# Attention and feed-forward block: where two groups' inverse softmax sums are computed

## The chip, the cores and the metric

The kernel runs on all 8 cores of one Trainium2 chip. Each core takes one of 8 sequences (512 tokens, 128 channels) through the whole block, and no core waits for another. The metric is the device time of the slowest core in microseconds. Three runs of the kernel before took 93.24, 93.27 and 93.38 us, median 93.27.

## What is computed

For each sequence: a layer norm, an attention over 16 heads of 8 channels with a relative position bias and without a mask, a residual, a second layer norm, a gated feed-forward with a token shift, and a residual.

```python
scores = jnp.einsum('bhqd,bhkd->bhqk', q, k) / np.sqrt(HEAD_DIM)
attn = jax.nn.softmax(scores + bias[None], axis=-1)
out = jnp.einsum('bhqk,bhkd->bhqd', attn, v)
out = out.transpose(0, 2, 1, 3).reshape(Bx, Lx, C)
return jnp.einsum('blc,dc->bld', out, wo) + bo
...
x = x + attention(layernorm(x))
x = x + ffn(layernorm(x))        # sigmoid(xr W_r) * (relu(xk W_k)^2 W_v)
```

The inverse sums of the title are the reciprocals of the softmax's denominators, one for each query and head.

## The kernel before

The scores are made twice. The first time (`max_scores`, L569) they are there only to find each query's maximum: 64 tiles of 128 queries by 512 keys, one for each of 16 heads and 4 blocks of queries. VectorE adds the position bias and takes the maximum of a tile (`maximum`, L1036) out of one of two PSUM banks (`ps_max`), so TensorE's tile n waits until VectorE is done with tile n - 2 (L566). The second time (`exp_scores`, L622 and L629) the scores are made transposed, with the maximum already subtracted through extra rows of the stacked queries (the shift rows), and ScalarE takes their exponential (L842) in 32 units. Between the two lies a way for each pair of heads: GpSimd splits the maxima into bf16 parts (`split_shift`, L1237), TensorE transposes them (L587 or L599), and they reach the query stack either by a copy (L831 and L1106, pairs 0, 1 and 7) or by a copy and a DMA that SP issues (L825, L465, pairs 2 to 6).

The heads form four groups of four. `p_v` (L657) multiplies a group's probabilities by the values and by a column of ones, so that the denominators come out as one row for each head. Groups 0 to 2 gather in `ps_out`, and are then copied to `o_t` (ScalarE at L939 for groups 0 and 1, VectorE at L1110 for group 2). VectorE then takes three steps for a group: `transpose_sums` (L1045) turns blocks of 32 so that the sums lie in a column, `invert_sums` (L1052) takes the reciprocal, `spread_inverse` (L1057) turns the reciprocals back, spread over the rows of a head. The three work in one set of buffers (`sums_t`, `inverse_t`, `inverse_wide`). GpSimd multiplies `o_t` by the result (`multiply_inverse`, L1253), which counts up `o_normed`. Group 3 is done at the end, by VectorE alone.

The order of each engine is written out by hand in ticks: tick t stands for maximum tile t, and ticks 64 to 81 have no tile. Each engine's program walks the ticks by itself; ticks of two engines meet only through semaphores. From tick 30 on, an exponential unit starts every second tick, on the even ones. The products of group 0 stand in the odd ticks 25 to 37, of group 1 in 41 to 53, of group 2 in 57 to 69; the first of each takes all 512 queries, the others a half. A group is copied one tick after its last product, and its three steps follow two, three and four ticks after the copy: ticks 40 to 42, 56 to 58 and 72 to 74, each behind the maximum tile of that tick if there is one. On GpSimd, `multiply_inverse` stands behind the splits of pair 4, pair 6 and pair 7.

TensorE projects the groups through `wo_pad` (`project_groups`, L667). In tick 74 it does so for groups 0 and 1, behind this wait and ahead of the scores of unit 30:

```python
if e == EXP_UNITS - 2:
    pe.wait_ge(shift_placed, 2 * len(DIRECT_PAIRS))
    pe.wait_ge(wo_loaded, 16)
    pe.wait_ge(o_normed, LAST - 1)
    project_groups(0, range(LAST - 1))
```

Behind the ticks it waits for all three groups (L783) and projects the rest.

Of the kernel before, what the change touches and what calls it, by code (L numbers as in the profile page):

```python
# [121 lines left out]
MAX_TICKS = PAIRS * TILES  # L122
# [2 lines left out]
FIRST_LOADED = 2  # L125
FIRST_EXPS = (11, 13, 15, 17, 20, 22, 24, 27)
EXP_UNITS = PAIRS * NB


SELECT_TICK, V_TICK, PROJ_BIAS_TICK = 2, 6, 10  # L130
# [7 lines left out]
LAST = GROUPS - 1  # L138
# [68 lines left out]
def attention_ffn_program(nc, x, weights, wo_padded, columns, bo_row, rel_bias, onehot, fconst, bconst, qconst,  # L207
                          select_bits, y):
    ctx = ExitStack()
    with ctx:  # L210
# [6 lines left out]
        def sem(name):  # L217
            return ctx.enter_context(nc.semaphore(name))
# [76 lines left out]
        def bits(rows, first, count):  # L295
            return bc_bits[rows, first:first + count].bitcast(BF16)
# [52 lines left out]
        inverse_spread, o_copied, o_normed = sem("inverse_spread"), sem("o_copied"), sem("o_normed")  # L349
# [12 lines left out]
        def shift_pair_at(t):  # L362

            for p in range(PAIRS):
                if t == TILES * (p + 1) - 1 + (SHIFT_LAG if p in DIRECT_PAIRS else LOADED_LAG):
                    return p
            return None

        def exp_unit_at(t):

            if t in FIRST_EXPS:
                return FIRST_EXPS.index(t)
            e, odd = divmod(t - TILES - EXP_LAG, 2)
            return e if not odd and len(FIRST_EXPS) <= e < EXP_UNITS else None

        def pv_unit_at(t):


            e, odd = divmod(t - 1 - TILES - EXP_LAG, 2)
            for g in range(GROUPS):  # L380
                units = LAST_PV_UNITS if g == LAST else PV_UNITS
                if not odd and e - 2 * NB * g in units:
                    return g, units.index(e - 2 * NB * g)
            return None

        def normed_group_at(t, lag):

            pv = pv_unit_at(t - lag)
            return pv[0] if pv is not None and pv[0] != LAST and pv[1] == len(PV_STEPS) - 1 else None

        def max_tile(n):

            return n // TILES, n % TILES // 2, n % 2
# [19 lines left out]
        def direct_bank(p, a):  # L413

            return ((ps_exp[0][:, 0, :], ps_exp[0][:, 1, :]), (ps_out, ps_misc), ps_max)[DIRECT_PAIRS.index(p)][a]
# [111 lines left out]
        def _(pe):  # L527
# [135 lines left out]
            def project_groups(half, groups):  # L663

                for n, blk in enumerate(half_blocks(half)):
                    for g in groups:
                        mm = pe.matmul(proj_banks(half)[:, n, 0:DIM], o_t[g][:, blk * P:(blk + 1) * P],  # L667
                                       wo_pad[:, g, :], start=g == 0, stop=g == LAST)
                return mm
# [51 lines left out]
            for t in range(TICKS):  # L721
# [41 lines left out]
                e = exp_unit_at(t)  # L763
                if e == EXP_UNITS - 2:

# [19 lines left out]

            pe.wait_ge(exped, EXP_UNITS)
            project_groups(1, range(LAST))
# [31 lines left out]
        def _(act):  # L819
            def copy_shift(p):  # L820
                act.wait_ge(shift_transposed, p - FIRST_LOADED + 1)
                if p >= FIRST_LOADED + 2:

                    act.wait_ge(shift_loaded[p % 2], 16 * ((p - FIRST_LOADED) // 2))
                nc.scalar.activation(shift_rows[p % 2][:, :], ps_misc[0:4 * NB, 0:P],  # L825
                                     ACT.Copy).then_inc(shift_copied, 1)

            def place_shift(p):
                for a in range(2):
                    act.wait_ge(rows_transposed, 2 * DIRECT_PAIRS.index(p) + a + 1)  # L830
                    nc.scalar.activation(q_stack[SHIFT_ROW:SHIFT_ROW + SHIFTS, 2 * p + a, :],  # L831
                                         direct_bank(p, a)[SHIFT_ROW:SHIFT_ROW + SHIFTS, :],
                                         ACT.Copy).then_inc(shift_placed, 1)

            def exponentials(e):
                p, kb = e // NB, e % NB
                g = p // 2
                if g >= 2 and e % (2 * NB) == 0:

                    act.wait_ge(pv_done, len(PV_STEPS) * (g - 1))  # L840
                act.wait_ge(exp_scored, e + 1)
                nc.scalar.activation(probs[g % 2][:, p % 2, :, kb, :], ps_exp[e % 2][:, :, :],  # L842
                                     ACT.Exp).then_inc(exped, 1)
# [74 lines left out]
            for t in range(TICKS):  # L918
                if t % TILES == 0 and t < MAX_TICKS:
                    p = t // TILES  # L920
                    nc.scalar.activation(k_stack[MAX_ROWS:EXP_ROWS, p, :], bits(slice(MAX_ROWS, EXP_ROWS), BC_KEYS, LEN),  # L921
                                         ACT.Copy, scale=k_scale[MAX_ROWS:EXP_ROWS, p:p + 1]).then_inc(k_const_ready, 1)
                p = shift_pair_at(t)
                if p in DIRECT_PAIRS[:-1]:
                    place_shift(p)
                elif p is not None and p != DIRECT_PAIRS[-1]:
                    copy_shift(p)
                if t == V_TICKS[-1]:
                    act.wait_ge(v_projected, 1)
                    act.wait_ge(v_filled, 1)  # L930
                    nc.scalar.activation(v_sb[:, :, :, 0:HD], ps_out[:, :].rearrange("p (n h d) -> p n h d", n=NB, h=HEADS),
                                         ACT.Copy).then_inc(v_ready, 1)
                if t == PROJ_BIAS_TICK:
                    act.wait_ge(proj_bias_done, 1)
                    nc.scalar.activation(proj_bias[:, :], ps_misc[:, 0:DIM], ACT.Copy).then_inc(proj_bias_ready, 1)
                g = normed_group_at(t, 1)
                if g is not None and g != LAST - 1:
                    act.wait_ge(pv_done, len(PV_STEPS) * (g + 1))
                    nc.scalar.activation(o_t[g][:, :], ps_out[:, :], ACT.Copy).then_inc(o_copied, 1)  # L939
                e = exp_unit_at(t - 1)  # L940
                if e is not None:
                    exponentials(e)
# [24 lines left out]
        def _(dve):  # L967
# [92 lines left out]
            steps = (transpose_sums, invert_sums, spread_inverse)  # L1060
# [27 lines left out]
            for a in range(2):  # L1088
                nc.vector.tensor_copy(q_stack[0:MAX_ROWS, a, 0:P], ps_exp[a][0:MAX_ROWS, 0, 0:P]
                                      ).then_inc(first_q_stacked, 1)  # L1090

            _, first, end = PIECES[-1]
            dve.wait_ge(qk_less, len(PIECES))
            nc.vector.tensor_copy(parts[:, 0, 1, first:end], qk_f[:, 0, first:end]).then_inc(qk_mid, 1)
            low_part(len(PIECES) - 1)

            for t in range(TICKS):
                if t < MAX_TICKS:
                    maximum(t)


                if shift_pair_at(t) == DIRECT_PAIRS[-1]:
                    p = DIRECT_PAIRS[-1]
                    for a in range(2):
                        dve.wait_ge(rows_transposed, 2 * DIRECT_PAIRS.index(p) + a + 1)
                        nc.vector.tensor_copy(q_stack[SHIFT_ROW:SHIFT_ROW + SHIFTS, 2 * p + a, :],  # L1106
                                              direct_bank(p, a)[SHIFT_ROW:SHIFT_ROW + SHIFTS, :]).then_inc(shift_placed, 1)
                if normed_group_at(t, 1) == LAST - 1:
                    dve.wait_ge(pv_done, PV_BEFORE_LAST)
                    nc.vector.tensor_copy(o_t[LAST - 1][:, :], ps_out[:, :]).then_inc(o_copied, 1)  # L1110

                for n, step in enumerate(steps):
                    g = normed_group_at(t, 3 + n)
                    if g is not None:
                        if n == 0:
                            dve.wait_ge(o_copied, g + 1)
                        elif n == 2 and g > 0:

                            dve.wait_ge(o_normed, g)
                        step(0, 1, g)  # L1120


            dve.wait_ge(o_normed, LAST)
# [47 lines left out]
        def _(pool):  # L1171
# [79 lines left out]
            def multiply_inverse(g):  # L1251
                pool.wait_ge(inverse_spread, g + 1)
                nc.gpsimd.tensor_tensor(o_t[g][:, :], o_t[g][:, :], inverse_wide[:, :], ALU.mult).then_inc(o_normed, 1)  # L1253
# [8 lines left out]
            for p in range(1, PAIRS):  # L1262
                split_shift(p)
                if p == 3:
                    prepare_ffn_weights()
                if p % 2 == 0 and p >= 4:
                    multiply_inverse(p // 2 - 2)
            multiply_inverse(LAST - 1)


# [32 lines left out]
```

## Time and profile before

The profiled execution took 93.27 us. Its span, from the first to the last instruction, is 91.1 us on the slowest core (core 6); the other cores' spans are 90.1 to 91.0 us.

| engine | busy us | share of the span | instructions |
|---|---|---|---|
| TensorE, matmuls | 82.4 | 91% | 1232 |
| TensorE, weight loads | 48.3 | 53% | 1232 |
| VectorE | 70.8 | 78% | 212 |
| ScalarE | 59.0 | 65% | 92 |
| GpSimd | 28.0 | 31% | 59 |

Weight loads run beside matmuls. A matmul's end in the record is modelled and reaches into the next one, so starts are what to compare. A maximum tile is two records, the pass over the tile and the short reading of its maximum. Rows of a timeline merge neighbours of one kind ("x4"); the bracket behind a row tells how long its engine had been idle and what ended that. All rows read below are of the slowest core unless their group names another. Granted clock 1.00 is TensorE's upper level, 2.4 GHz, and 0.50 the lower, 1.2 GHz.

### The profile page before, as it was taken

How to read it: one execution, taken by the hardware profiler on the slowest of the kernel's cores; microseconds unless marked ns; L12 is line 12 of the kernel's file. 1: busy time of each engine (PE TensorE's matmuls, PEld its weight loads, DVE VectorE, ACT ScalarE, POOL GpSimd, SP SyncE). 2: the span in 40 equal slices, each digit the busy share in tenths (PEclk: the TensorE clock that was granted, in tenths of full speed). 3: DMA queues.
4: the chain of work that ended last, by engine and by line, in shares of the span. 5: the costliest groups of instructions: out<-in, count | busy, mean ns of one | idle time of the engine just before them, and what ended most of it. 6: DMA issues, size and time to landing. Idle time of an engine off the chain costs nothing.

```text
span 91.0 us, 3020 instructions; the slowest of 8 cores (90.1 to 91.1 us)
## 1 busy us (share of the span) xinstructions
PE 82.4 (91%) x1232; PEld 48.3 (53%) x1232; DVE 70.8 (78%) x212; ACT 59.0 (65%) x92; POOL 28.0 (31%) x59
## 2 busy tenths in 40 slices
PE   5984999999998999599998999998999999999930
PEld 2333643445534435287534676444684897855920
DVE  4988489997799998779999989999656405885760
ACT  0757854475689985379895598975769670058710
POOL 7998979961411010045013110105100410000000
PEclk9999999999999999999999999999999999999999
DMA  2840868414799769640362620000000000000003
GB/s 59 214 84 12 89 172 148 107 29 111 57 152 314 146 160 276 119 79 11 90 43 29 121 23 2 0 7 5 7 0 0 7 0 0 0 0 0 7 0 115
DMA packets 8828, 6.36 MB, mean 70 GB/s; under 512 B 2765, under 2 KB 8654, under 8 KB 8814
## 3 DMA queue, kind: packets, MB, share of 16 engines
q1 hardware_dynamic: 8478, 5.97, 32.3%
q10 hardware_dynamic: 336, 0.20, 0.8%
q8 instruction: 10, 0.16, 0.8%
q14 instruction: 4, 0.03, 0.2%
HBM read 4.66 MB, written 1.48 MB: 68 GB/s over the span
## 4 chain that ended last, share of the span: by engine, by line
PE 51%; DVE 32%; DMA 6%; ACT 4%; issue 3%; DVEq 0%; POOL 0%
DVE ps_max L1036 16%; PE ps_max L569 9%; PE ps_out L657 8%; PE ps_exp L622 8%; DMA q_stack<-shift_rows 3%; PE ps_exp L629 3%; PE ps_exp L546 3%; DMA x_in<-x 3%; PE ps_max L667 2%; ACT probs L842 2%; PE ps_max L802 2%; DVE xn L1007 2%; DVE maxes L1036 2%; PE ps_misc L657 2%; PE ps_out L750 2%
## 5 line engine op out<-in xcount | busy, mean ns | idle before, releaser
L1036 DVE CUSTOM_DVE_ANT_0 ps_max<-ps_max,bias_tab 128x512 f32<-128x512 f32 x64 | 42.8, 711 | 4.2 <-PE ps_max L569 3.1
L842 ACT ACTIVATE probs<-ps_exp 128x1024 f32<-128x1024 f32 x32 | 32.5, 1024 | 11.2 <-PE ps_exp L629 10.8
L569 PE MATMUL ps_max<-k_stack,q_stack 96*32 96x512 bf16 x256 | 27.4, 384 | 1.3 <-DVE maxes L1036 1.0
L622 PE MATMUL ps_exp<-q_stack,k_stack 116*32 116x512 bf16 x256 | 26.8, 381 | 1.0 <-DMA q_stack<-shift_rows 0.9
L629 PE MATMUL ps_exp<-band_tab,bc_bits 96*32 96x128 bf16 (+4 forms) x256 | 19.6, 240 | 0.0
L657 PE MATMUL ps_out<-probs,v_sb 128*32 128x256 f32 (+1 forms) x200 | 18.5, 404 | 0.0
L569 PEld LDWEIGHTS ps_max<-k_stack,q_stack 96*32 96x32 bf16 x256 | 7.8, 93 | 13.7 <-DVE maxes L1036 8.8
L622 PEld LDWEIGHTS ps_exp<-q_stack,k_stack 116*32 116x32 bf16 x256 | 9.4, 95 | 3.9 <-DMA q_stack<-shift_rows 1.7
L629 PEld LDWEIGHTS ps_exp<-band_tab,bc_bits 96*32 96x32 bf16 x256 | 9.5, 98 | 3.4
L1237 POOL CAST shift_parts<-maxes 128x8 bf16<-128x8 f32 x8 | 1.5, 189 | 27.8 <-issue 17.0
L1036 DVE DVE_READ_ACCUMULATOR2_ANT maxes<- 128x1 f32 x64 | 9.0, 140 | 0.0
L657 PEld LDWEIGHTS ps_out<-probs,v_sb 128*32 128x32 f32 x200 | 7.1, 110 | 1.7
L1253 POOL TENSOR_TENSOR o_t<-o_t,inverse_wide 128x512 f32<-128x512 f32 x3 | 3.8, 1280 | 11.8 <-DVE inverse_wide L1057 11.8
L849 ACT ACTIVATE log_variance<-moments,eps_col 128x2 f32<-128x2 f32 x4 | 1.2, 295 | 7.3 <-DVE moments L987 7.2
L921 ACT ACTIVATE k_stack<-bc_bits,k_scale 20x512 bf16<-20x512 bf16 x8 | 5.6, 714 | 0.2
L530 PE MATMUL ps_max<-warm 128*64 128x512 bf16 x14 | 4.8, 503 | 1.0 <-DVE warm L1062 1.0
L1224 POOL COPY bias_tab<-near_bias 128x768 bf16<-128x768 bf16 x6 | 4.7, 821 | 0.0
L546 PE MATMUL ps_exp<-parts,sel_bits 128*32 128x128 bf16 (+2 forms) x54 | 4.2, 308 | 0.0
L1045 DVE STREAM_TRANSPOSE sums_t<-ps_misc 128x256 f32<-128x256 f32 x1 | 0.5, 450 | 4.5 <-PE ps_misc L657 4.5
L898 ACT ACTIVATE q_stack<-ps_exp 96x384 bf16<-96x384 f32 (+1 forms) x4 | 2.2, 539 | 2.1 <-PE ps_exp L546 2.1
L530 PEld LDWEIGHTS ps_max<-warm 128*64 128x64 bf16 x14 | 1.8, 143 | 2.9 <-issue 1.5
L1057 DVE STREAM_TRANSPOSE inverse_wide<-inverse_t 128x512 f32<-128x512 f32 (+1 forms) x5 | 3.0, 592 | 0.1
(138 smaller groups left out, 117.5 us busy)
## 6 DMA issues: line engine op xcount, KB each, us to landing
bias_tab<-bias_line_dram SPq DMA_DIRECT2D x8, 128.0 KB, 4.7
k_stack<-k_image SPq DMA_DIRECT2D x6, 96.0 KB, 2.5
q_stack<-q_image SPq DMA_DIRECT2D x12, 48.0 KB, 2.3
band_tab<-band_line_dram SPq DMA_DIRECT2D x3, 180.0 KB, 5.6
q_stack<-qconst SPq DMA_DIRECT2D x2, 144.0 KB
w_sb<-weights SPq DMA_DIRECT2D x2, 128.0 KB, 3.0
wo_pad<-wo_padded SPq DMA_DIRECT2D x1, 256.0 KB, 6.1
y<-y_sb SPq DMA_DIRECT2D x2, 128.0 KB, 1.9
```

The source lines that it names most:

```text
L530: pe.matmul(bank[0:P // 2, :], warm[:, :], warm[:, :].unsqueeze(1).broadcast_to([P, 2 * LEN // P, P // 2]), start=True, stop=True)
L546: mm = pe.matmul(bank[c * CHUNK:(c + 1) * CHUNK, cols], selection(SEL_Q + ((part * FIRST_PAIRS + p) * 2 + a) * MAX_ROWS, c), parts[:, 0, p ...
L569: mm = pe.matmul(ps_max[n % 2][c * CHUNK:(c + 1) * CHUNK, :], q_stack[0:MAX_ROWS, 2 * p + a, first:first + CHUNK], k_stack[0:MAX_ROWS, p, ...
L622: pe.matmul(ps_exp[e % 2][c * CHUNK:(c + 1) * CHUNK, a, :], k_stack[0:EXP_ROWS, p, first:first + CHUNK], q_stack[0:EXP_ROWS, 2 * p + a, :] ...
L629: mm = pe.matmul(ps_exp[e % 2][c * CHUNK:(c + 1) * CHUNK, a, kb * P:kb * P + width], bits(slice(0, PARTS * CHUNK), BC_CHUNK, CHUNK), band, ...
L657: mm = pe.matmul(bank[32 * j:32 * j + 32, first:end], v_sb[:, kb, GH * g + j, :], probs[g % 2][:, j // 2, j % 2, kb, first:end], start=kb ...
L842: nc.scalar.activation(probs[g % 2][:, p % 2, :, kb, :], ps_exp[e % 2][:, :, :], ACT.Exp).then_inc(exped, 1)
L921: nc.scalar.activation(k_stack[MAX_ROWS:EXP_ROWS, p, :], bits(slice(MAX_ROWS, EXP_ROWS), BC_KEYS, LEN), ACT.Copy, scale=k_scale[MAX_ROWS:E ...
L1036: nc.vector.tensor_tensor_reduce(ps_max[n % 2][:, :], ps_max[n % 2][:, :], window, 1.0, -3.0e38, ALU.add, ALU.max, maxes[p % 2][:, a, qb:q ...
L1057: nc.vector.transpose(inverse_wide[:, b.start * QUAD:b.stop * QUAD], inverse_t[:, b].unsqueeze(2).broadcast_to([P, b.stop - b.start, QUAD] ...
L1224: nc.gpsimd.tensor_copy(tab, near).then_inc(late_tab_filled, 1)
L1253: nc.gpsimd.tensor_tensor(o_t[g][:, :], o_t[g][:, :], inverse_wide[:, :], ALU.mult).then_inc(o_normed, 1)
```

## The change

The three steps of groups 0 and 1 leave ticks 40 to 42 and 56 to 58 and stand in ticks 66 to 71, behind the last maximum tile (63) and the shift rows of the last pair (65). Those of group 2 stay in ticks 72 to 74. The copies to `o_t` stay where they were. On GpSimd the three products stand behind the split of the last pair. No instruction is added or taken away.

```diff
+NORM_TICK, NORM_TICKS = MAX_TICKS + 2, 3
...
-        def normed_group_at(t, lag):
-
-            pv = pv_unit_at(t - lag)
+        def copied_group_at(t):
+
+            pv = pv_unit_at(t - 1)
             return pv[0] if pv is not None and pv[0] != LAST and pv[1] == len(PV_STEPS) - 1 else None
+
+        def norm_step_at(t):
+
+            g, n = divmod(t - NORM_TICK, NORM_TICKS)
+            return (g, n) if 0 <= g < LAST and n < 3 else None
...
-                if normed_group_at(t, 1) == LAST - 1:
+                if copied_group_at(t) == LAST - 1:
                     dve.wait_ge(pv_done, PV_BEFORE_LAST)
                     nc.vector.tensor_copy(o_t[LAST - 1][:, :], ps_out[:, :]).then_inc(o_copied, 1)
 
-                for n, step in enumerate(steps):
-                    g = normed_group_at(t, 3 + n)
-                    if g is not None:
-                        if n == 0:
-                            dve.wait_ge(o_copied, g + 1)
-                        elif n == 2 and g > 0:
-
-                            dve.wait_ge(o_normed, g)
-                        step(0, 1, g)
+                if norm_step_at(t) is not None:
+                    g, n = norm_step_at(t)
+                    if n == 0:
+                        dve.wait_ge(o_copied, g + 1)
+                    elif n == 2 and g > 0:
+
+                        dve.wait_ge(o_normed, g)
+                    steps[n](0, 1, g)
...
-                if p % 2 == 0 and p >= 4:
-                    multiply_inverse(p // 2 - 2)
-            multiply_inverse(LAST - 1)
+            for g in range(LAST):
+                multiply_inverse(g)
```

## Rows read from the trace of the kernel before

**Rows 1.** The page, busy us of each engine, its share and instructions.

```profile
PE 82.4 (91%) x1232; PEld 48.3 (53%) x1232; DVE 70.8 (78%) x212; ACT 59.0 (65%) x92; POOL 28.0 (31%) x59
```

**Rows 2.** The page, the chain that ended last, shares by engine and line.

```profile
DVE ps_max L1036 16%; PE ps_max L569 9%; PE ps_out L657 8%; PE ps_exp L622 8%; DMA q_stack<-shift_rows 3%; PE ps_exp L629 3%; PE ps_exp L546 3%; DMA x_in<-x 3%; PE ps_max L667 2%; ACT probs L842 2%; PE ps_max L802 2%; DVE xn L1007 2%; DVE maxes L1036 2%; PE ps_misc L657 2%; PE ps_out L750 2%
```

**Rows 3.** Timeline of VectorE, ticks 40 to 43: start, us, engine, line, operation.

```profile
46.58 0.71 DVE L1045 STREAM_TRANSPOSE sums_t<-o_t 128x512 f32<-128x512 f32 x1
...
47.80 0.25 DVE L1052 RECIPROCAL inverse_t<-sums_t 128x16 f32<-128x16 f32 x1
...
48.55 0.71 DVE L1057 STREAM_TRANSPOSE inverse_wide<-inverse_t 128x512 f32<-128x512 f32 x1
49.18 0.67 DVE L1036 CUSTOM_DVE_ANT_0 ps_max<-ps_max,bias_tab 128x512 f32<-128x512 f32 x1
49.77 0.14 DVE L1036 DVE_READ_ACCUMULATOR2_ANT maxes<- 128x1 f32 x1
```

**Rows 4.** Timeline of VectorE, two tiles in a row, ticks 44 and 45.

```profile
49.77 0.73 DVE L1036 CUSTOM_DVE_ANT_0 ps_max<-ps_max,bias_tab 128x512 f32<-128x512 f32 x1
...
50.41 0.73 DVE L1036 CUSTOM_DVE_ANT_0 ps_max<-ps_max,bias_tab 128x512 f32<-128x512 f32 x1
```

**Rows 5.** Timeline of TensorE, maximum scores of ticks 44 to 47.

```profile
48.93 0.43 PE L569 MATMUL ps_max<-k_stack,q_stack 96*32 96x512 bf16 x4
...
49.96 0.40 PE L569 MATMUL ps_max<-k_stack,q_stack 96*32 96x512 bf16 x4 [0.32 <-DVE maxes L1036]
...
50.89 0.39 PE L569 MATMUL ps_max<-k_stack,q_stack 96*32 96x512 bf16 x4
...
51.40 0.43 PE L569 MATMUL ps_max<-k_stack,q_stack 96*32 96x512 bf16 x4
```

**Rows 6.** Timeline of VectorE behind the last maximum tile.

```profile
66.58 1.31 DVE L1106 CAST q_stack<-ps_max 2x512 bf16<-2x512 f32 x2 [1.01 <-PE ps_max L587]
69.31 0.69 DVE L1110 COPY o_t<-ps_out 128x512 f32<-128x512 f32 x1 [1.42 <-PE ps_out L657]
70.03 0.71 DVE L1045 STREAM_TRANSPOSE sums_t<-o_t 128x512 f32<-128x512 f32 x1
70.78 0.25 DVE L1052 RECIPROCAL inverse_t<-sums_t 128x16 f32<-128x16 f32 x1
71.14 0.71 DVE L1057 STREAM_TRANSPOSE inverse_wide<-inverse_t 128x512 f32<-128x512 f32 x1
```

**Rows 7.** Timeline of GpSimd, the product of group 2.

```profile
72.00 1.29 POOL L1253 TENSOR_TENSOR o_t<-o_t,inverse_wide 128x512 f32<-128x512 f32 x1 [5.89 <-DVE inverse_wide L1057]
```

**Rows 8.** Timeline of TensorE, projections in tick 74 and behind the ticks.

```profile
70.71 1.16 PE L667 MATMUL ps_max<-wo_pad,o_t 128*128 128x128 f32 x8
...
76.57 0.71 PE L667 MATMUL ps_max<-wo_pad,o_t 128*128 128x128 f32 x4
```

**Rows 9.** Timeline of ScalarE, the exponential of unit 30.

```profile
72.66 1.02 ACT L842 ACTIVATE probs<-ps_exp 128x1024 f32<-128x1024 f32 x1 [0.77 <-PE ps_exp L629]
```

**Rows 10.** Timelines: shift rows of pairs 3 and 4 issued, and the scores behind them.

```profile
42.35 0.65 SPq L465 DMA_DIRECT2D q_stack<-shift_rows  x1
...
48.32 0.62 SPq L465 DMA_DIRECT2D q_stack<-shift_rows  x1
...
44.21 0.45 PE L622 MATMUL ps_exp<-q_stack,k_stack 116*32 116x512 bf16 x4
...
51.11 0.39 PE L622 MATMUL ps_exp<-q_stack,k_stack 116*32 116x512 bf16 x4
```

**Rows 11.** TensorE's clock: timelines of start and end, core 2's last matmuls and window.

```profile
0.95 3.62 PE L530 MATMUL ps_max<-warm 128*64 128x512 bf16 x8 [0.95 <-DVE warm L1062]
...
79.61 2.99 PE L530 MATMUL ps_out<-warm 128*64 128x512 bf16 x13
...
85.50 1.06 PE L814 MATMUL ps_exp<-w_sb,k_act 128*128 128x128 f32 x8
...
89.60:89.80 0.20, 0.00 (x0) 0.00 (x0) 0.00 (x0) 0.00 (x0) 0.00 (x0) 0.50 0.00 0
```

More of the change, by code:

```diff
@@ L935, in _ @@
                     nc.scalar.activation(proj_bias[:, :], ps_misc[:, 0:DIM], ACT.Copy).then_inc(proj_bias_ready, 1)
-                g = normed_group_at(t, 1)
+                g = copied_group_at(t)
                 if g is not None and g != LAST - 1:
```

## The prediction

> **What bounds the kernel now.** I first read the page's busy shares: TensorE 91%, VectorE 78% [rows 1]. Two engines that high mean that the bound changes hands, so the shares settle nothing, and the chain of work that ended last comes next: the maximum tiles on VectorE (L1036, 16%) are its largest entry, and every other large one is TensorE's [rows 2]. So time removed from VectorE counts only where VectorE is the one waited for. That has to be looked up at two places: where the moved steps stand now, between maximum tiles, and where they go, between the last maximum tile and the first instruction that needs their result.
>
> At the old place I read VectorE's timeline around the steps of group 0, which stand behind the tiles of ticks 40, 41 and 42. From the reading of the maximum of tile 40 (46.58, where the first step starts too) to that of tile 43 (49.77) are 3.19 us [rows 3]. Three tiles that follow each other freely take 3 x 0.64 = 1.92 us [rows 4], so the three steps cost VectorE 1.27 us per group. Then the same place on TensorE: its maximum scores start at 48.93 (tick 44), 49.96 (45), 50.89 (46) and 51.40 (47) [rows 5]. An even tick with no wait takes 51.40 - 50.89 = 0.51 us, the even tick 44 takes 1.03, and the record names the reading of a maximum as what ended the wait. So TensorE loses 1.03 - 0.51 = 0.52 us there, not 1.27: the rest is covered by the product of probabilities and values in ticks 41 and 43, which keeps TensorE longer than VectorE needs for a tile. Group 1 shows the same wait once more, two in all.
>
> At the new place I read the tail. VectorE places the shift rows of pair 7 (L1106) from 66.58 to 66.58 + 1.31 = 67.89, is idle, and copies group 2 at 69.31 [rows 6]. TensorE starts the projection of groups 0 and 1 (L667, behind the wait for two normalised groups at L769) at 70.71 [rows 8]. Today both have long been normalised then, and it waits for nothing.
>
> **The change part by part.**
>
> (1) Six VectorE steps leave the tiles (groups 0 and 1, three each). VectorE is relieved of 2 x 1.27 = 2.54 us; the path gains 2 x 0.52 = 1.04 us, because past 0.52 us TensorE's own work is what the next tile waits for. Could the shorter stretch be held up by something else? In tick 46 the scores of pair 4 need shift rows that come by DMA. For pair 3 that DMA was issued at 42.35, and the scores that waited for it began at 44.21: 1.86 us [rows 10]. Pair 4's was issued at 48.32, ahead of the place where the gain arises, so it lands at about 50.18; the scores began at 51.11 [rows 10] and would now at 50.59. 0.4 us are left: no wait, but no further gain either. The gain lies between 0 (the scores wait for something that I don't see) and 2.54 (VectorE alone sets the pace); I take 1.04, which the starts of rows 5 give directly.
>
> (2) On GpSimd the products of groups 0 and 1 (L1253) move behind the split of pair 7. No split or DMA becomes earlier by that: the splits wait for maxima of VectorE. The SP queue has no part in the steps and nothing is moved past its DMAs. Cost and gain nothing by themselves.
>
> (3) The tail gets a chain of two groups. I work it out on the clock of the old trace, as all of the tail moves by the gain together. VectorE's program order there is: shift rows of pair 7 (tick 65), three steps of group 0 (66 to 68), sum transposition of group 1 (69), copy of group 2 (70, which stands ahead of the step of that tick), reciprocal of group 1 (70), spreading of group 1 (71). Group 2's own sequence gives all spacings [rows 6]: 0.03 from the end of an instruction to a transposition, 70.78 - 70.03 = 0.75 from transposition to reciprocal, 71.14 - 70.78 = 0.36 from reciprocal to spreading, and 72.00 - 71.14 = 0.86 from the spreading to the product on GpSimd, which takes 1.29 [rows 7]. A transposition lets the next instruction start after 49.18 - 48.55 = 0.63 [rows 3].
> - Group 0: transposition 67.92, reciprocal 68.67, spreading 69.03, product 69.89 to 71.18.
> - Group 1: transposition 69.03 + 0.63 = 69.66; copy of group 2 at 70.29, for 0.69; reciprocal 70.98; spreading at 71.34 (it waits for group 0's product, 71.18: done); product 72.20 to 73.49.
> - From a finished releaser to TensorE's first matmul are 49.96 - (49.77 + 0.14) = 0.05 [rows 3, 5]. TensorE goes on at 73.54 instead of 70.71.
>
> That is a wait of 2.83 us where there was none. Behind it in TensorE's order stand the projection itself, the scores of units 30 and 31 and all products of the last group; ScalarE's last two exponentials wait for these scores, and VectorE's last group for the products. Does any slack there swallow it? ScalarE's exponential of unit 30 today stood idle for 0.77 us until TensorE had its scores [rows 9], so it follows TensorE, and TensorE has no gap up to the last group's projection at 76.57 [rows 8]. The wait counts in full.
>
> The remaining edits of this part: the copy of group 2 comes at 70.29 instead of 69.31, needed by TensorE only behind the long wait: nothing. Group 2's own steps follow at 71.34 + 0.63 = 71.97, its spreading waits for group 1's product (73.49), its product ends at about 73.54 + 0.86 + 1.29 = 75.69, and TensorE asks for it at 76.57 + 2.83 = 79.40: covered with 3.7 us.
>
> The ends for the wait: below, the two products don't stand in each other's way and GpSimd answers at once, 0.2 us less (2.6); above, each of the eight hand-overs is 0.05 us longer (3.2).
>
> (4) Sum, against the profiled execution's own 93.27 us (span 91.1, the rest lies around it; the median of the runs is 93.27 too): 93.27 - 1.04 + 2.83 = 95.06 us.
>
> **A rule that bears on the wait.** No TensorE idle time of this size stands inside the work today. At the end of the program one is seen: on core 2 the last matmuls end at 85.50 + 1.06 = 86.56 and the granted clock is 0.50 at 89.6, the 1.2 GHz level; on other cores it had not fallen when they ended. At the start of the program eight warming matmuls take 3.62 us at the lower level, 0.45 us each, against 2.99 / 13 = 0.23 late in the program [rows 11]. The Trainium skill, page "TensorE: Matmul & The Clock Gate", section "Why this matters for your kernels", says to avoid long idle gaps between bursts of matmuls because the clock then goes back to half rate; by that rule the change costs more than its wait. The core 2 row agrees that idleness does this; whether this wait suffices no row here shows.
>
> **The rivals.**
> - *The clock falls in the wait* (what the page named above would have) on at least one core (the slowest core is the time). Then the work behind it runs at half rate for a while. If the low stretch is as long as the warming one at the start, 3.62 us, half of that is lost: 95.06 + 1.8 = 96.9. If all TensorE work from 70.71 to 79.61 ran so, up to 104. For it: the core 2 row, and eight cores that can each be hit. Against it: there the idle time was longer than 2.83 us. Chance 0.14.
> - *No gain between the tiles*: some other wait takes over at once, as the 0.4 us that the shift rows of pair 4 leave is little. 93.27 + 2.83 = 96.1. Against it: in tick 46 and after, TensorE's starts follow its own work. Chance 0.07.
> - *VectorE alone bounds the tiles*: the whole 2.54 us come off, 93.27 - 2.54 + 2.83 = 93.56. Against it: the named wait is one per group, and TensorE's odd tick 45 takes 50.89 - 49.96 = 0.93 [rows 5], more than a tile's 0.64. Chance 0.04.
> - *Faster: the chain in the tail ends before TensorE asks for it.* Place: the wait at L769 in tick 74. It decides by whether the second product is ready 70.71 - 67.89 = 2.82 us after the shift rows are placed; my working needs 73.49 - 67.89 = 5.60. Then the gain alone stands: 93.27 - 1.04 = 92.2. For it speaks only that VectorE is idle there today; it would need half of my spacings to be wrong. Chance 0.04. With it goes 0.02 for an outcome where both effects cancel.
>
> **How the numbers follow.** A difference under about 0.2% (0.19 us) can't be told from none here. The wait with its gain: chance 0.69, and its own range is 94.8 (2.6 of wait) to 95.5 (3.2). Slower by over 0.2% are that case, the fallen clock, no gain, and VectorE alone, together 0.94; same 0.02; faster 0.04. The range of 8 in 10 takes in the likeliest case, no gain at 96.1, and the mild half of the fallen clock, to 96.9; that leaves 0.17 out: 94.5 to 96.9.
>
> **What would show it.** In the profile after: tiles 41 to 43 follow each other without steps between them, and TensorE's even tick 44 is back at about 0.5 us; the last tile ends 1.0 us earlier; in the tail an idle TensorE ahead of L667, ended by GpSimd's product at L1253, of about 2.8 us; and the granted clock behind it at 1.00 or 0.50, which tells the first rival apart. The prediction is wrong if L667 starts without waiting, or if the last tile doesn't come earlier.

## The result and the profile after

The changed kernel takes 97.72 us (median of 4 runs, 97.37 to 97.87) against 93.32 us before: a ratio of 1.0445 with a 95% interval of 1.0396 to 1.0495, so 4.4 us slower. Forecast were 95.06 us and a range of 94.5 to 96.9. The direction was right, the likeliest case was not: the time lies beyond the range, on the side of the first rival. In 6 of the 26 executions of the kernel before that were timed beside the experiments, one or two cores show a mean clock of 0.964 or 0.982 and the time is 95.2 to 97.4 us; the ratios leave these out, and where in them the clock fell no trace shows.

The page of the profile after (the profiled execution took 97.87 us): the busy line answers to [rows 1], the entries of the chain to [rows 2]. The clock line is one digit for each of 40 slices, in tenths. Both pages, this one and that of [rows 1] and [rows 2], show core 1 (spans 95.5 and 91.0 us), which is within 0.1 us of the slowest core, not the slowest core itself.

```profile
span 95.5 us, 3018 instructions; the slowest of 8 cores (91.6 to 95.6 us)
...
PE 86.8 (91%) x1232; PEld 52.8 (55%) x1232; DVE 70.6 (74%) x212; ACT 59.2 (62%) x92; POOL 28.1 (29%) x59
...
PEclk9999999999999999999999999999995569999999
...
PE 66%; DVE 15%; issue 9%; DMA 4%; POOL 2%; ACT 1%; DVEq 0%; SPq 0%
PE ps_max L575 14%; PE ps_exp L628 10%; PE ps_out L663 10%; DVE ps_max L1042 5%; DMA rb_sb<-rel_bias 4%; PE ps_exp L635 4%; PE ps_max L673 3%; PE ps_max L536 3%; PE ps_exp L552 3%; PE ps_misc L663 2%; PE ps_max L808 2%; PE ps_out L756 2%; DVE inverse_wide L1063 2%; PE ps_exp L546 1%; PE ps_exp L673 1%
```

Three things are to be seen. The maximum tiles of VectorE went from 16% of the chain to 5%: the relief between the tiles is real. TensorE has the same 1232 matmuls but is busy for 4.4 us more on this core, 2.3 us more on core 5. And the granted clock, 9 throughout before, drops to 5 in two slices and 6 in a third. Spans and clocks by core show that this is not the same everywhere:

```profile
core 0: 91.6 us, clock 0.992
core 1: 95.5 us, clock 0.963
core 2: 93.3 us, clock 0.979
...
core 5: 95.6 us, clock 0.964
core 6: 92.4 us, clock 0.992
```

Before, the cores lay within 1.0 us of each other; now within 4.0, and the cores with the lowest mean clock have the longest spans. The slowest core is the metric, so one core at a fallen clock is enough.

Two cores, cut at the same four instructions, give the whole account. Times are stretches in us between the reading of the first maximum, that of the last, the start of the projection of groups 0 and 1 (L667, now L673), the start of the feed-forward matmuls (L802, now L808), and the end of the span:

| stretch | core 6 before | core 6 after | core 5 after |
|---|---|---|---|
| 64 maximum tiles | 48.97 | 47.87 | 47.68 |
| last tile to projection | 5.29 | 8.08 | 8.07 |
| projection to feed-forward | 13.01 | 12.98 | 15.87 |
| feed-forward to the end | 7.38 | 7.40 | 7.39 |

Core 5 before differs from core 6 before by at most 0.03 us in the first three. So on core 5 the change brings -1.3 (tiles), +2.8 (wait) and +2.9 (the stretch behind the wait), 4.4 us in all; on core 6 the last term is missing.

The 64 tiles gain 1.1 us on core 6 and 1.3 on core 5 because the first 40 of them, where nothing was changed, differ from core to core in both kernels (30.1 to 31.0 us before, 30.1 to 31.6 after). From tile 40 to tile 63, where the steps had stood, every core took 18.8 us before and 17.6 after.

**Between the tiles.** VectorE's timeline of core 6, ticks 40 to 43, answers to [rows 3]:

```profile
46.34 0.14 DVE L1042 DVE_READ_ACCUMULATOR2_ANT maxes<- 128x1 f32 x1
46.34 0.73 DVE L1042 CUSTOM_DVE_ANT_0 ps_max<-ps_max,bias_tab 128x512 f32<-128x512 f32 x1
46.99 0.14 DVE L1042 DVE_READ_ACCUMULATOR2_ANT maxes<- 128x1 f32 x1
47.53 0.70 DVE L1042 CUSTOM_DVE_ANT_0 ps_max<-ps_max,bias_tab 128x512 f32<-128x512 f32 x1 [0.40 <-PE ps_max L575]
48.15 0.14 DVE L1042 DVE_READ_ACCUMULATOR2_ANT maxes<- 128x1 f32 x1
48.15 0.73 DVE L1042 CUSTOM_DVE_ANT_0 ps_max<-ps_max,bias_tab 128x512 f32<-128x512 f32 x1
48.80 0.14 DVE L1042 DVE_READ_ACCUMULATOR2_ANT maxes<- 128x1 f32 x1
```

The steps are gone, tile 40 to tile 43 take 48.80 - 46.34 = 2.46 us instead of 3.19, and where the first step stood VectorE now waits 0.40 us for TensorE: the bound changed hands. TensorE's maximum scores of ticks 43 to 45 on the same core, which answer to [rows 5]:

```profile
47.06 0.43 PE L575 MATMUL ps_max<-k_stack,q_stack 96*32 96x512 bf16 x4
47.60 0.44 PE L575 MATMUL ps_max<-k_stack,q_stack 96*32 96x512 bf16 x4
48.55 0.46 PE L575 MATMUL ps_max<-k_stack,q_stack 96*32 96x512 bf16 x4
49.04 0.39 PE L575 MATMUL ps_max<-k_stack,q_stack 96*32 96x512 bf16 x2
```

(The first is tick 42's.) The even tick 44 takes 49.04 - 48.55 = 0.49 us instead of 1.03. Tick 42 gained as well, which the prediction had left out: from 47.06 to 47.60 are 0.54 us, and before they were 0.68, as the same two starts of the kernel before show:

```profile
47.31 0.43 PE L569 MATMUL ps_max<-k_stack,q_stack 96*32 96x512 bf16 x4
47.99 0.40 PE L569 MATMUL ps_max<-k_stack,q_stack 96*32 96x512 bf16 x4
```

**In the tail.** VectorE, GpSimd and TensorE of core 6, which answer to [rows 6 to 8]:

```profile
65.15 1.31 DVE L1112 CAST q_stack<-ps_max 2x512 bf16<-2x512 f32 x2 [1.07 <-PE ps_max L593]
...
66.50 0.71 DVE L1051 STREAM_TRANSPOSE sums_t<-o_t 128x512 f32<-128x512 f32 x1
67.24 0.25 DVE L1058 RECIPROCAL inverse_t<-sums_t 128x16 f32<-128x16 f32 x1
67.53 0.71 DVE L1063 STREAM_TRANSPOSE inverse_wide<-inverse_t 128x512 f32<-128x512 f32 x1
68.16 0.67 DVE L1051 STREAM_TRANSPOSE sums_t<-o_t 128x512 f32<-128x512 f32 x1
68.86 0.69 DVE L1116 COPY o_t<-ps_out 128x512 f32<-128x512 f32 x1
69.47 0.24 DVE L1058 RECIPROCAL inverse_t<-sums_t 128x16 f32<-128x16 f32 x1
69.82 0.71 DVE L1063 STREAM_TRANSPOSE inverse_wide<-inverse_t 128x512 f32<-128x512 f32 x1
...
70.61 1.26 POOL L1258 TENSOR_TENSOR o_t<-o_t,inverse_wide 128x512 f32<-128x512 f32 x1 [0.95 <-DVE inverse_wide L1063]
...
72.02 1.13 PE L673 MATMUL ps_max<-wo_pad,o_t 128*128 128x128 f32 x8 [2.67 <-POOL o_t L1258]
```

The chain is the forecast one, step by step, with group 2's copy between group 1's transposition and reciprocal. GpSimd's product of group 1 ends at 71.87, and TensorE, idle for 2.67 us by the record, goes on 0.15 us later.

**Behind the wait.** The stretches of core 5 from the wait to the end of the attention (columns: the stretch and its length, busy us and instructions of TensorE, its weight loads, VectorE, ScalarE, GpSimd, then the granted clock, DMA share and GB/s):

```profile
71.00:72.00 1.00, 0.00 (x0) 0.00 (x0) 0.70 (x2) 0.00 (x0) 1.00 (x1) 0.80 0.00 0
72.00:73.00 1.00, 0.66 (x3) 0.69 (x4) 0.71 (x1) 0.00 (x0) 0.20 (x1) 0.50 0.00 0
73.00:74.00 1.00, 1.00 (x7) 1.00 (x6) 0.00 (x0) 0.00 (x0) 0.98 (x1) 0.50 0.00 0
74.00:76.00 2.00, 2.00 (x26) 1.24 (x29) 0.00 (x0) 0.20 (x1) 0.29 (x1) 0.50 0.03 8
76.00:78.00 2.00, 2.00 (x28) 1.57 (x23) 0.00 (x0) 0.82 (x1) 0.00 (x0) 0.50 0.00 0
78.00:79.00 1.00, 1.00 (x23) 0.88 (x18) 0.00 (x0) 0.43 (x1) 0.00 (x0) 0.79 0.00 0
79.00:80.00 1.00, 1.00 (x24) 0.91 (x20) 0.00 (x0) 0.60 (x1) 0.00 (x0) 1.00 0.00 0
```

The clock falls to the 1.2 GHz level inside the wait (the projection starts at 72.34) and is back at full only in 78 to 79. TensorE gets through 26 matmuls in 74 to 76; core 6, at 1.00, gets through 51 in the same stretch. Half of the work time between 72.34 and about 78.4 is 3.0 us, and 2.9 were lost.

On core 2 the projection starts at 71.29, behind a wait of the same 2.67 us, and the clock falls only then:

```profile
71.00:72.00 1.00, 0.71 (x6) 0.74 (x7) 0.71 (x1) 0.00 (x0) 0.18 (x2) 1.00 0.00 0
72.00:73.00 1.00, 1.00 (x16) 0.62 (x19) 0.00 (x0) 0.00 (x0) 1.00 (x1) 0.70 0.00 0
75.00:76.00 1.00, 1.00 (x20) 0.77 (x15) 0.00 (x0) 0.00 (x0) 0.00 (x0) 0.60 0.00 0
76.00:77.00 1.00, 1.00 (x28) 0.95 (x24) 0.00 (x0) 0.70 (x1) 0.00 (x0) 1.00 0.00 0
```

The fall thus has two prices in this execution. On cores 1, 3 and 5 the clock fell 0.7 to 0.9 us before TensorE went on, and the stretch from the projection to the feed-forward matmuls became 2.8 to 2.9 us longer than on core 6; on cores 2, 4 and 7 it fell 0.6 to 1.1 us after, and the same stretch became 1.6 to 1.7 us longer.

### The profile page after: what moved, and what is told of

It is laid out like the page before. It is cut to its first block, busy times and chain, and to the rows that moved or that the text cites. A ratio compares the mean times of both kernels' runs of the same rounds, so it can differ in the third digit from the quotient of the medians.

```text
span 95.5 us, 3018 instructions; the slowest of 8 cores (91.6 to 95.6 us)
## 1 busy us (share of the span) xinstructions
PE 86.8 (91%) x1232; PEld 52.8 (55%) x1232; DVE 70.6 (74%) x212; ACT 59.2 (62%) x92; POOL 28.1 (29%) x59
## 4 chain that ended last, share of the span: by engine, by line
PE 66%; DVE 15%; issue 9%; DMA 4%; POOL 2%; ACT 1%; DVEq 0%; SPq 0%
PE ps_max L575 14%; PE ps_exp L628 10%; PE ps_out L663 10%; DVE ps_max L1042 5%; DMA rb_sb<-rel_bias 4%; PE ps_exp L635 4%; PE ps_max L673 3%; PE ps_max L536 3%; PE ps_exp L552 3%; PE ps_misc L663 2%; PE ps_max L808 2%; PE ps_out L756 2%; DVE inverse_wide L1063 2%; PE ps_exp L546 1%; PE ps_exp L673 1%
## 5 line engine op out<-in xcount | busy, mean ns | idle before, releaser
L575 PE MATMUL ps_max<-k_stack,q_stack 96*32 96x512 bf16 x256 | 27.9, 384 | 0.6 <-DVE maxes L1042 0.3
L628 PE MATMUL ps_exp<-q_stack,k_stack 116*32 116x512 bf16 x256 | 28.5, 396 | 0.1
L635 PE MATMUL ps_exp<-band_tab,bc_bits 96*32 96x128 bf16 (+4 forms) x256 | 20.8, 246 | 0.0
L663 PE MATMUL ps_out<-probs,v_sb 128*32 128x256 f32 (+1 forms) x200 | 19.4, 415 | 0.0
L635 PEld LDWEIGHTS ps_exp<-band_tab,bc_bits 96*32 96x32 bf16 x256 | 10.5, 100 | 2.9
L628 PEld LDWEIGHTS ps_exp<-q_stack,k_stack 116*32 116x32 bf16 x256 | 10.3, 98 | 3.1 <-DMA q_stack<-shift_rows 0.8
L663 PEld LDWEIGHTS ps_out<-probs,v_sb 128*32 128x32 f32 x200 | 7.7, 113 | 1.5
L536 PE MATMUL ps_max<-warm 128*64 128x512 bf16 x14 | 6.4, 632 | 1.0 <-DVE warm L1068 1.0
L673 PE MATMUL ps_max<-wo_pad,o_t 128*128 128x128 f32 x16 | 3.4, 363 | 2.7 <-POOL o_t L1258 2.7
L673 PEld LDWEIGHTS ps_max<-wo_pad,o_t 128*128 128x128 f32 x16 | 2.8, 260 | 3.4 <-issue 3.4
```

Source lines behind the costliest of these rows:

```text
L536: pe.matmul(bank[0:P // 2, :], warm[:, :], warm[:, :].unsqueeze(1).broadcast_to([P, 2 * LEN // P, P // 2]), start=True, stop=True)
L575: mm = pe.matmul(ps_max[n % 2][c * CHUNK:(c + 1) * CHUNK, :], q_stack[0:MAX_ROWS, 2 * p + a, first:first + CHUNK], k_stack[0:MAX_ROWS, p, ...
L628: pe.matmul(ps_exp[e % 2][c * CHUNK:(c + 1) * CHUNK, a, :], k_stack[0:EXP_ROWS, p, first:first + CHUNK], q_stack[0:EXP_ROWS, 2 * p + a, :] ...
L635: mm = pe.matmul(ps_exp[e % 2][c * CHUNK:(c + 1) * CHUNK, a, kb * P:kb * P + width], bits(slice(0, PARTS * CHUNK), BC_CHUNK, CHUNK), band, ...
L663: mm = pe.matmul(bank[32 * j:32 * j + 32, first:end], v_sb[:, kb, GH * g + j, :], probs[g % 2][:, j // 2, j % 2, kb, first:end], start=kb ...
```

## The experiments

The theory after the result: the wait of 2.7 us costs itself, and lets TensorE's clock fall on most cores, which costs the slowest nearly 3 us more; the relief between the tiles gives 1.2 back. A rival for the clock: the stretch of tiles has become denser, and that is what the clock answers to. A rival for the wait: any step put behind the last tile has to cost a long wait. Each ratio is to the kernel before, timed again beside the run: its median was 93.41 us beside the wait alone, the half filled wait and the changed kernel again, 93.75 us beside the others.

**The wait filled.** TensorE keeps matmuls of zeros going ahead of its wait in tick 74.

```diff
+                    keep_warm(ps_max[0][:, :], 12)
                     pe.wait_ge(o_normed, LAST - 1)
                     project_groups(0, range(LAST - 1))
```

> The changed kernel with 12 warming matmuls (0.22 us each at full rate, 2.6 us) ahead of TensorE's wait of 2.67 us in tick 74. Theory A, the idle wait lets the clock fall: the wait keeps its length, but the granted clock stays 1.00 on all cores and the time is that of the cores whose clock did not fall, 93.3 + 1.5 = 94.8 us. Rival B, the clock falls because the stretch of tiles has become denser: the clock falls as before and the time stays at 97.7 us.

Measured: 95.03 us, ratio 1.0152 (1.0090 to 1.0213). That is 1.4 us slower than before instead of 4.4; the wait is as long as ever, and the clock stays up. On core 1:

```profile
69.45 2.78 PE L536 MATMUL ps_max<-warm 128*64 128x512 bf16 x12
72.15 1.16 PE L673 MATMUL ps_max<-wo_pad,o_t 128*128 128x128 f32 x8
...
72.10:74.00 1.90, 1.90 (x29) 1.55 (x32) 0.69 (x1) 0.00 (x0) 1.13 (x1) 1.00 0.00 0
74.00:76.00 2.00, 2.00 (x51) 1.82 (x45) 0.00 (x0) 1.50 (x2) 0.14 (x1) 1.00 0.03 8
```

The product of group 1 is ready at the same distance behind the last tile; only the idleness is gone, and with it 3 us. The tiles are as dense here as in the changed kernel (17.6 us from tile 40 to tile 63), so the density alone does not do it.

**The wait alone.** The kernel before, with nothing moved; in tick 74 TensorE waits for all three groups, so for group 2's product.

```diff
-                    pe.wait_ge(o_normed, LAST - 1)
+                    pe.wait_ge(o_normed, LAST)
```

> The kernel before, nothing moved; TensorE in tick 74 only waits for three normalised groups instead of two, so for the product of group 2 (ready at 73.3, asked for at 70.7 in the old trace): a wait of 2.6 us alone, without the denser tiles. Theory A: the idle wait alone lets the clock fall on some cores (granted clock 0.50 behind it), so the time is more than the wait: 2.6 us and between 1 and 3 us more, 4 to 5.5 us above the kernel before. Rival B, it takes the denser tiles: granted clock 1.00 behind the wait, 2.6 us above the kernel before.

Measured: 97.73 us, ratio 1.0508 (1.0419 to 1.0597), 4.7 us slower by the ratio and 4.3 by the medians. Core 7, the slowest:

```profile
73.44 1.53 PE L667 MATMUL ps_max<-wo_pad,o_t 128*128 128x128 f32 x8 [2.62 <-POOL o_t L1253]
...
73.40:74.00 0.60, 0.56 (x5) 0.59 (x6) 0.00 (x0) 0.00 (x0) 0.00 (x0) 1.00 0.00 0
74.00:75.00 1.00, 1.00 (x10) 0.78 (x12) 0.00 (x0) 0.00 (x0) 0.00 (x0) 0.51 0.00 0
75.00:77.00 2.00, 2.00 (x28) 1.38 (x32) 0.00 (x0) 0.62 (x1) 0.00 (x0) 0.50 0.04 8
77.00:78.00 1.00, 1.00 (x24) 0.85 (x20) 0.00 (x0) 0.41 (x1) 0.00 (x0) 0.79 0.00 0
```

A wait of 2.62 us with the steps between the tiles as they were: the clock falls all the same, on seven of the eight cores, here half a microsecond after the projection has begun. Of core 7's 4.3 us, 2.7 are the wait and 1.6 the fallen clock (from the projection to the feed-forward matmuls 14.59 us instead of 13.01); the other six cores lost the same 1.6, so the dearer case of the changed kernel did not occur in this execution. Together with the first experiment this settles the cause: idleness of TensorE in this place, neither the denser tiles nor the moved steps.

**Half of the wait filled.** As the first, with 6 warming matmuls instead of 12.

> The changed kernel with 6 warming matmuls (1.3 us) instead of 12 ahead of the wait in tick 74, so about 1.4 us of it stay idle. If any idle time of that size lets the clock fall: 0.50 behind the wait on some cores and 3 to 4 us above the kernel before. If only the long one does: 1.00 on all cores behind it and 1.5 us above the kernel before, as with 12.

Measured: 94.97 us, ratio 1.0161 (1.0097 to 1.0225), the same as with 12. On core 1, the slowest, 1.17 us of the wait stay idle and the clock stays at 1.00; on no core did it fall behind the wait, and in none of the four executions was a core's mean clock under 0.99:

```profile
69.92 1.48 PE L536 MATMUL ps_max<-warm 128*64 128x512 bf16 x6
72.57 1.16 PE L673 MATMUL ps_max<-wo_pad,o_t 128*128 128x128 f32 x8 [1.17 <-POOL o_t L1259]
```

So the 1.2 us that stay idle here cost their own length only. The changed kernel itself, timed beside these two, gave 97.58 us and a ratio of 1.0458 (1.0412 to 1.0504):

> The changed kernel again, beside the two others on the same chip: 4.2 us above the kernel before, with the clock at 0.50 behind the wait on some cores.

**One group alone.** The kernel before, with the steps of group 1 moved to ticks 66 to 68 and its product behind the last split; group 0 stays between the tiles.

```diff
                 for n, step in enumerate(steps):
                     g = normed_group_at(t, 3 + n)
+                    if t in (66, 67, 68) and t - 66 == n:
+                        g = 1
+                    elif g == 1:
+                        g = None
                     if g is not None:
...
-                if p % 2 == 0 and p >= 4:
-                    multiply_inverse(p // 2 - 2)
-            multiply_inverse(LAST - 1)
+                if p == 4:
+                    multiply_inverse(0)
+            for g in range(1, LAST):
+                multiply_inverse(g)
```

> The kernel before with the steps of group 1 alone moved, to ticks 66 to 68; group 0 stays between the tiles. Theory A: one group's gain of 0.62 us (half of the 1.24 seen), and the chain in the tail is short: the product of group 1 is ready at 71.2 on the old clock, 0.5 us after TensorE asks for it, no fall of the clock: 93.3 - 0.6 + 0.5 = 93.2 us. Rival, any step behind the last tile costs a long wait: over 94 us.

Measured: 93.71 us, ratio 0.9980 (0.9937 to 1.0023): no difference that can be told. Core 6:

```profile
71.29 1.13 PE L667 MATMUL ps_max<-wo_pad,o_t 128*128 128x128 f32 x8 [0.53 <-POOL o_t L1257]
```

From tile 40 to tile 63 one group's gain of 0.63 us is there (18.21 us instead of 18.84), and the wait is the forecast half microsecond, which eats it. Steps behind the last tile don't have to be expensive; it is the second group in the chain that makes the wait long.

**The one that asks, moved.** The changed kernel, with the projection of groups 0 and 1 taken out of tick 74 and put behind the ticks, and as its control the kernel before with the same edit alone.

```diff
-                if e == EXP_UNITS - 2:
-                    pe.wait_ge(shift_placed, 2 * len(DIRECT_PAIRS))
-                    pe.wait_ge(wo_loaded, 16)
-                    pe.wait_ge(o_normed, LAST - 1)
-                    project_groups(0, range(LAST - 1))
...
+            pe.wait_ge(shift_placed, 2 * len(DIRECT_PAIRS))
+            pe.wait_ge(wo_loaded, 16)
             pe.wait_ge(o_normed, LAST)
-            project_groups(0, [LAST - 1])
+            project_groups(0, range(LAST))
```

> The changed kernel, and the projection of groups 0 and 1 moved out of tick 74 to behind the ticks, where it stands together with that of group 2. Theory A: the gain of 1.24 us stays, the wait is gone, the clock stays at 1.00, TensorE's work is the same in another order: 92.1 us. Rival: the projection, 1.1 us, now lies on the path at the end: 93.2 us.

> The kernel before with only the projection of groups 0 and 1 moved behind the ticks. Theory A: TensorE has the same work in another order and waits nowhere more: 93.3 us, within 0.2. Rival: the 1.1 us of the projection lie on the path at the end: 94.4 us.

Measured: with the change 92.80 us, ratio 0.9882 (0.9823 to 0.9941), faster than both kernels, by 0.6 to 1.8% of the kernel before; without it 93.68 us, ratio 1.0003 (0.9972 to 1.0035). The late projection is worth nothing by itself and lets the change keep its gain. Core 2, the slowest of the faster one:

```profile
70.33 0.40 PE L628 MATMUL ps_exp<-q_stack,k_stack 116*32 116x512 bf16 x4 [0.25 <-ACT probs L843]
...
75.11 1.60 PE L673 MATMUL ps_max<-wo_pad,o_t 128*128 128x128 f32 x12
```

The projection starts without a wait. ScalarE's exponential of unit 30 now follows the one before it without the pause of [rows 9], and TensorE waits 0.25 us for ScalarE instead, as it does in the control too. The ratio stands for 1.1 us of the expected 1.24.

## Why the prediction missed

- *The steps between the tiles (part 1).* Right in kind and a little small in size. The path gained not 0.52 us a group but 0.62 ((65.42 - 46.58) - (63.94 - 46.34) = 1.24 us for both, from tile 40 to tile 63 on core 6). The term left out is tick 42, which became shorter by 0.14 us without a wait being named in the row, a little more than the difference. Of VectorE's relief, reckoned at 2.54 us, 1.3 were worth nothing, where the prediction had 1.5.
- *GpSimd (part 2).* Right: nothing moved against the tiles but the products. The split of pair 5, for one, starts 6.23 us behind tile 40 before and 5.66 after, no more than the tiles' own gain.
- *The chain in the tail (part 3).* Right: a wait of 2.83 was forecast, the projection starts 8.08 - 5.29 = 2.79 us later. All of it counted: on core 6 the stretch behind it kept its length (12.98 against 13.01).
- *The clock.* Here the prediction failed: its sum has nothing for a fallen clock, and the slowest cores lost 2.9 us by it. It gave the fall a chance of 0.14, and what it held against it was that on core 2 TensorE had been idle for longer than 2.83 us when the clock fell behind the end of the program. One core's one fall was read as the least that it takes. In the changed kernel the clock of core 5 fell while the wait still lasted, that of core 2 about a microsecond after TensorE had gone on, and cores 0 and 6 kept it through the same wait. The metric asks for the worst of eight, and with eight cores to be hit one of them is: in each of the ten executions on record, four here and six when the changed kernel was timed again, at least one core's mean clock is 0.963 or 0.964, that of the longest spans in the list above.
- *Its price.* The rival's mild case (1.8 us, a low stretch as long as the eight warming matmuls of [rows 11]) is what cores 2, 4 and 7 paid (1.6 to 1.7 us), but the slowest decide, and they paid 2.9. The length of that low stretch was read from the duration of the eight matmuls, 0.45 us each; the profile's granted clock says 1.00 there, so it was a weak source, and that it came near is in part luck. With the measured price the working gives 93.3 - 1.24 + 2.8 + 2.9 = 97.8, which is the time that was seen.
- *The other rivals.* That the chain would end in time (faster), that there would be no gain, and that VectorE alone sets the pace are all refuted by the rows above.

The rule of the Trainium skill that the prediction put beside the sum, page "TensorE: Matmul & The Clock Gate", section "Why this matters for your kernels", asks to leave no long idle gaps between bursts of matmuls since the clock then goes to half rate. The trace agrees, with 0.50 behind a gap of 2.67 us on core 5, and on six of the eight cores a gap of this size is long enough; the prediction had weighed the rule too lightly against one row of its own.

What stays open: which cores are hit in an execution, and which of them before TensorE goes on and which after. The runs show that it changes from core to core with the same wait, and no experiment here set it. Open is also what lowered the clock of single cores in some executions of the kernel before, which has no such wait in its trace.

## What to carry to other kernels

Work taken off a busy engine has to be followed to the first instruction that asks for its result: here 2.5 us were moved away from 64 tiles, gave 1.24, and met a consumer that stood 2.8 us too early; moving that consumer, which cost nothing, turned a loss of 4.4 us into a gain of 1.1. A wait of TensorE like that of 2.6 us here is not priced by its length alone: look at the granted clock of every core behind it, and fill it or break it up. Where the metric is the slowest of eight cores, an effect that hits some of the cores, and not the same ones each time, can decide every execution, as it did here in ten of ten, and then belongs in the sum and not among the rivals.

## What the runs showed of the hardware

- Idle stretches of TensorE of 0.53 us (one group alone) and 1.17 us (half filled) left the granted clock behind them at 1.00; those of 2.62 and 2.67 us took it to 0.50 on seven and on six of the eight cores of the profiled executions, some of them up to about 1.5 us after the work had begun again (core 1 of the wait alone, where the projection starts at 73.23 and the granted clock is 0.87 in 74 to 75).
- Once fallen, it stayed for microseconds of continuous matmuls: on core 5 until the stretch of 78 to 79, with the projection begun at 72.34; 2.9 us were lost. Where it fell after the work had begun again, 1.6 to 1.7 us were lost (cores 2, 4 and 7 of the changed kernel), and 1.6 on all seven cores of the wait alone.
- Twelve matmuls of zeros with 64 columns of weights were enough to hold it, and so were six.
